# A three-layer graph attention block: layer 3's leaky scores and leaky output by ScalarE's Prelu from PSUM, the raw score row spread, the neighbour clamp one step earlier

**Profiler page.** How to read it: one execution, slowest core, us unless ns; L and a number is a source line. 1 busy time by engine, 2 the same in 40 slices (tenths; PEclk the granted TensorE clock), 3 DMA queues, 4 the chain that set the end, 5 groups by cost and what they waited for, 6 DMA issues and landing times.

```text
span 912.2 us, 16867 instructions
## 1 busy us (share of the span) xinstructions
PE 844.7 (93%) x6240; PEld 790.7 (87%) x6240; DVE 722.7 (79%) x1831; ACT 509.5 (56%) x1141; POOL 372.4 (41%) x380
## 2 busy tenths in 40 slices
PE   3689999999999999999999999999999999999864
PEld 3588999999999999999999999999999999998753
DVE  6756879887878988787897978788798878879533
ACT  4344665747475574746556574756647475653523
POOL 5333544443454434344444444444443434533221
PEclk9799999999999999999999999999999999999977
DMA  7010101111110011111001111110011110000000
GB/s 259 24 47 24 48 1 47 47 47 48 47 47 24 24 48 47 47 48 47 28 23 44 47 47 47 48 47 28 20 47 47 47 47 25 1 1 25 1 23 23
DMA packets 27647, 37.37 MB, mean 41 GB/s; under 512 B 944, under 2 KB 18736, under 8 KB 27568
## 3 DMA queue, kind: packets, MB, share of 16 engines
q1 hardware_dynamic: 27568, 36.31, 12.1%
HBM read 27.92 MB, written 8.39 MB: 40 GB/s over the span
## 4 chain that ended last, share of the span: by engine, by line
PE 71%; DVE 22%; ACT 3%; issue 2%; POOL 1%; DMA 1%; SPq 0%; POOLq 0%; DVEq 0%
PE sums L933 41%; PE proj L899 21%; DVE prob L688 6%; DVE prob L755 4%; PE rows L916 4%; DVE hn L836 3%; DVE z L704 2%; PE rows L908 2%; PE turn L952 2%; PE turn L885 2%; DVE prob L733 1%; DVE elu L715 1%; ACT low_row L490 1%; ACT xl L398 1%; DMA o<-in_L_gnn_att_dst 1%
## 5 line engine op out<-in xcount | busy, mean ns | idle before, releaser
L933 PE MATMUL sums<-y,prob 128*128 128x129 f32 x2048 | 260.7, 280 | 6.4 <-DVE prob L688 5.3
L933 PEld LDWEIGHTS sums<-y,prob 128*128 128x128 f32 x2048 | 244.6, 194 | 15.8 <-DVE prob L688 7.6
L933 PE MATMUL sums<-xl,prob 128*128 128x256 f32 (+1 forms) x1024 | 234.3, 382 | 6.7 <-DVE prob L733 5.0
L688 DVE SCALAR_TENSOR_TENSOR prob<-rows,r,mask 128x512 f32<-128x512 f32 x320 | 223.8, 742 | 1.2 <-PE rows L916 1.0
L933 PEld LDWEIGHTS sums<-xl,prob 128*128 128x128 f32 x1024 | 190.0, 191 | 35.1 <-issue 5.6
L899 PE MATMUL proj<-w,hT 128*128 128x264 f32 (+2 forms) x1152 | 157.0, 292 | 6.4 <-POOL hT L340 6.2
L899 PEld LDWEIGHTS proj<-w,hT 128*128 128x128 f32 x1152 | 146.5, 193 | 9.1 <-POOL hT L340 6.9
L340 POOL TENSOR_TENSOR hT<-whole,hT 128x512 fp32r<-128x512 f32 x64 | 80.2, 1273 | 173.5 <-ACT hT L413 173.5
L398 ACT COPY xl<-proj 128x258 f32<-128x258 f32 (+2 forms) x256 | 95.5, 373 | 86.0 <-PE proj L899 82.1
L349 POOL TENSOR_TENSOR y<-xl,y 128x512 f32<-128x512 f32 x64 | 71.5, 1147 | 134.4 <-ACT y L420 134.4
L340 POOL TENSOR_TENSOR h2T<-whole,h2T 128x512 fp32r<-128x512 f32 x64 | 82.3, 1286 | 81.0 <-ACT h2T L413 81.0
(11 more groups left out here) (80 smaller groups left out, 1030.8 us busy)
## 6 DMA issues: line engine op xcount, KB each, us to landing
adj_in<-in_adj SPq DMA_DIRECT2D x16, 1024.0 KB, 5.0
x_in<-in_x SPq DMA_DIRECT2D x16, 512.0 KB, 3.8
out_x<-o SPq DMA_DIRECT2D x16, 512.0 KB, 2.8
prob<-in_L_gnn_W SPq DMA_DIRECT2D x2, 512.0 KB, 7.2
o<-in_L_gnn_att_src SPq DMA_DIRECT2D x1, 256.0 KB, 4.7
o<-in_L_gnn_att_dst SPq DMA_DIRECT2D x1, 256.0 KB, 6.3
prob<-in_L_gnn_W SPq DMA_DIRECT2D x1, 256.0 KB, 8.6
small<-in_L_gnn_a SPq DMA_DIRECT2D x2, 128.0 KB, 7.9
```

Source lines behind the costliest of these rows:

```text
L688: nc.vector.scalar_tensor_tensor(out=into[:, c, :], in0=rows_b[k][:], scalar=sc.r[:, c, i:i + 1], in1=mask[b.slot][:, c, :], op0=ALU.max, ...
L933: last = nc.tensor.matmul(sums_b[k][:, j * n:(j + 1) * n], weight[:, c, d * P:(d + 1) * P], y(c), start=(c == 0), stop=(c == NC - 1))
```

**Starting point.**

| | before |
|---|---|
| median of 3 runs | 913.82 us (913.32 to 917.29) |
| the profiled execution | 914.34 us, span 912.2 us |
| TensorE matmul busy | 844.7 us (93%) |
| VectorE busy | 722.7 us (79%) |
| ScalarE busy | 509.5 us (56%) |
| GpSimd busy | 372.4 us (41%) |
| mean granted TensorE clock | 0.979 of full speed |
| chain that ended last, by engine | PE 71%, DVE 22%, ACT 3%, issue 2% |

**Task.**

```python
def gat_layer(x, mask, W, a_src, a_dst, bias, concat):      # layers 1 (4 heads) and 2 (1 head)
    xl = (x @ W).reshape(B, N, H, F)
    asrc = einsum('bnhf,hf->bnh', xl, a_src); adst = einsum('bnhf,hf->bnh', xl, a_dst)
    e = leaky_relu(asrc[:, :, None, :] + adst[:, None, :, :], 0.2)
    attn = softmax(where(mask[..., None], e, -1e9), axis=1)
    ...                                                       # sum over sources, + bias

def _L1_gnn_ref(h, W, a, adj):                              # layer 3
    Wh = h @ W
    s_i = Wh @ a[:F_out, 0]; s_j = Wh @ a[F_out:, 0]
    e = _leaky(s_i[:, :, None] + s_j[:, None, :])             # slope 0.2
    e = where(adj > 0, e, -9e15)
    attention = softmax(e, axis=1)                            # over the rows i of a column j
    return _leaky(einsum('bij,bjf->bif', attention, Wh))

h = maximum(layernorm(x), 0)
x = x + layer2(elu(layer1(h)))
h = maximum(layernorm(x), 0)
x = x + _L1_gnn_ref(h, W, a, adj)
```

**Change tried.**

- Layer 3's score row is spread from the raw source scores, as soon as layer 3's last projection is evicted, and after the first of the four layer-1 projections instead of after the second.
- ScalarE makes the leaky scores of each chunk with one Prelu straight from the row bank, with the other score as bias; VectorE's four passes and ScalarE's scaled copy of the row go. The column's largest score is taken out in the exponential, as a bias per partition (`shift3`).
- ScalarE makes the leaky output with a Prelu from PSUM; VectorE's maximum goes.
- VectorE takes layer 1's peak and scores ahead of layer 3's first two masked passes, and computes `keep` and `empty` at the end of the step before, with operations of another form.

```diff
-                                     ACT.Copy, scale=SLOPE).then_inc(small_made, 1)
+                                     ACT.Prelu, alpha=SLOPE).then_inc(sums_free, 1)
...
+            def leaky3(s, c):
+                use, b = ROWS.use(s, "row3")
+                act.wait_ge(rows_full, use + 1)
+                nc.scalar.activation(prob3[:, c, :], rows_b[b][:], ACT.Prelu, bias=xl3[:, c, DIM + 1:DIM + 2],
+                                     alpha=SLOPE).then_inc(leaky_made, 1)
+
             def exps3(s, c):
-                act.wait_ge(expo_made, s.tail.n * NC + (c + 1))
-                nc.scalar.activation(prob3[:, c, :], prob3[:, c, :], ACT.Exp, scale=keep[:, c:c + 1]).then_inc(e3_made, 1)
+                act.wait_ge(leaky_made, s.tail.n * NC + (c + 1))
+                if c == 0:
+                    act.wait_ge(shift3_made, s.tail.n + 1)
+                nc.scalar.activation(prob3[:, c, :], prob3[:, c, :], ACT.Exp, scale=keep[:, c:c + 1],
+                                     bias=shift3[:, c:c + 1]).then_inc(e3_made, 1)
...
# ScalarE's step
                     proj1(s, 1)
                 if s.tail:
-                    use, b = ROWS.use(s, "row3")
-                    act.wait_ge(rows_full, use + 1)
-                    nc.scalar.activation(low_row[:], rows_b[b][:], ACT.Copy, scale=SLOPE).then_inc(low_row_made, 1)
+                    leaky3(s, 0)
                 if s.front:
                     proj1(s, 2)
                 if s.tail:
+                    leaky3(s, 1)
+                if s.front:
+                    proj1(s, 3)
+                if s.tail:
+                    leaky3(s, 2)
+                    leaky3(s, 3)
                     exps3(s, 0)
-                if s.front:
-                    proj1(s, 3)
-                if s.tail:
                     exps3(s, 1)
                     exps3(s, 2)
...
# VectorE: scores3, leaky_sums (gone), neighbours (new)
-                nc.vector.tensor_scalar(sc3.rel[:], xl3[:, :, DIM:DIM + 1], sc3.top[:], None, ALU.subtract
-                                        ).then_inc(reach_made[2], 1)
-                settle(nc.vector.tensor_scalar(low_col[:], xl3[:, :, DIM + 1], sc3.top[:], 0.0, ALU.add, ALU.max))
-                settle(nc.vector.tensor_scalar(low_col[:], low_col[:], -FALL, None, ALU.mult))
+                settle(nc.vector.tensor_scalar(above3[:], xl3[:, :, DIM + 1], sc3.top[:], None, ALU.add))
+                settle(nc.vector.scalar_tensor_tensor(out=largest3[:], in0=above3[:], scalar=SLOPE, in1=above3[:],
+                                                      op0=ALU.mult, op1=ALU.max))
+                nc.vector.scalar_tensor_tensor(out=shift3[:], in0=largest3[:], scalar=-1.0, in1=keep[:],
+                                               op0=ALU.mult, op1=ALU.mult).then_inc(shift3_made, 1)
...
-            def leaky_sums(s, a):
-                use, k = SUMS.use(s, "sum3", a)
-                dve.wait_ge(small_made, s.tail.n * 2 + (a + 1))
-                nc.vector.tensor_tensor(small[:, 2 * a:2 * a + 2, :], small[:, 2 * a:2 * a + 2, :],
-                                        sums_b[k][:].rearrange("p (c f) -> p c f", c=2), ALU.max
-                                        ).then_inc(sums_free, 1)
+            def neighbours(s):
+                n = count[s.back.slot]
+                settle(nc.vector.scalar_tensor_tensor(out=keep[:], in0=n[:], scalar=1.0, in1=n[:],
+                                                      op0=ALU.min, op1=ALU.min))
+                settle(nc.vector.scalar_tensor_tensor(out=empty[:], in0=keep[:], scalar=-1.0, in1=minus_ones[:],
+                                                      op0=ALU.mult, op1=ALU.subtract))
...
# VectorE's step
-                if s.tail:
-                    settle(nc.vector.tensor_scalar(keep[:], count[s.tail.slot][:], 1.0, None, ALU.min))
-                    settle(nc.vector.tensor_scalar(empty[:], keep[:], -1.0, 1.0, ALU.mult, ALU.add))
-                    use, k = ROWS.use(s, "row3")
-                    dve.wait_ge(low_row_made, s.tail.n + 1)
-                    for c in range(NC):
-                        nc.vector.scalar_tensor_tensor(out=prob3[:, c, :], in0=low_row[:], scalar=low_col[:, c:c + 1],
-                                                       in1=rows_b[k][:], op0=ALU.add, op1=ALU.max
-                                                       ).then_inc(expo_made, 1)
+                if s.front:
+                    peak(s, "1", 0, xl1[:, :, WIDE:WIDE + HEADS], sc1)
+                if s.tail:
+                    dve.wait_ge(leaky_made, (s.tail.n + 1) * NC)
                     nc.vector.engine_nop().then_inc(rows_free, 1)
+                if s.front:
+                    scores1(s)
+                if s.tail:
                     weights3(s, 0)
-                if s.front:
-                    peak(s, "1", 0, xl1[:, :, WIDE:WIDE + HEADS], sc1)
-                if s.tail:
                     weights3(s, 1)
-                if s.front:
-                    scores1(s)
-                if s.tail:
                     weights3(s, 2)
...
-                    leaky_sums(s, 0)
-                    leaky_sums(s, 1)
+                    dve.wait_ge(sums_free, SUMS.use(s, "sum3", 1)[0] + 1)
...
                     peak(s, "3", 2, xl3[:, :, DIM:DIM + 1], sc3)
+                    neighbours(s)
                     scores3(s)
...
# TensorE's step
                     proj1(s, 0)
+                if s.tail:
+                    use, _ = PROJ.use(Step(s.t - 1), "proj3", NC - 1)
+                    spread_row(s, "row3", xl3[:, :, DIM:DIM + 1], proj_free, use + 1)
+                if s.front:
                     proj1(s, 1)
-                if s.tail:
-                    spread_row(s, "row3", sc3.rel, reach_made[2], s.tail.n + 1)
-                if s.front:
                     proj1(s, 2)
```

More of the change, by code:

```diff
@@ L189, in gat_block @@
         rz2 = sb("rz2", [P, NC])
-        low_row = sb("low_row", [P, NODES])
-        low_col = sb("low_col", [P, NC])
+        above3 = sb("above3", [P, NC])
+        largest3 = sb("largest3", [P, NC])
+        shift3 = sb("shift3", [P, NC])
         z3 = sb("z3", [P, NC])
@@ L246, in gat_block @@
         elu_made = sem("elu_made")
-        low_row_made = sem("low_row_made")
-        expo_made = sem("expo_made")
+        shift3_made = sem("shift3_made")
+        leaky_made = sem("leaky_made")
         e3_made = sem("e3_made")
         rz3_made = sem("rz3_made")
-        small_made = sem("small_made")
         out_made = sem("out_made")
@@ L435, in elu_turned, with leaky_sums @@
                 turned_hi(s, f"elu{h}", 0, h2T, h)
-            def low_sums(s, a):
+            def leaky_sums(s, a):
                 use, b = SUMS.use(s, "sum3", a)
@@ L493, in step @@
                 if s.tail:
-                    exps3(s, 0)
+                    leaky3(s, 1)
                 if s.front:
@@ L497, in step @@
                 if s.tail:
+                    leaky3(s, 2)
+                    leaky3(s, 3)
+                    exps3(s, 0)
                     exps3(s, 1)
@@ L522, in step @@
                 if s.tail:
-                    low_sums(s, 0)
+                    leaky_sums(s, 0)
                 if s.back:
@@ L526, in step @@
                 if s.tail:
-                    low_sums(s, 1)
+                    leaky_sums(s, 1)
                 if s.back:
@@ L748, in step @@
                     prepare_w2_w3()
-                if s.tail:
-                    settle(nc.vector.tensor_scalar(keep[:], count[s.tail.slot][:], 1.0, None, ALU.min))
-                    settle(nc.vector.tensor_scalar(empty[:], keep[:], -1.0, 1.0, ALU.mult, ALU.add))
-                    use, k = ROWS.use(s, "row3")
-                    dve.wait_ge(low_row_made, s.tail.n + 1)
-                    for c in range(NC):
-                        nc.vector.scalar_tensor_tensor(out=prob3[:, c, :], in0=low_row[:], scalar=low_col[:, c:c + 1],
-                                                       in1=rows_b[k][:], op0=ALU.add, op1=ALU.max
-                                                       ).then_inc(expo_made, 1)
-                    nc.vector.engine_nop().then_inc(rows_free, 1)
-                    weights3(s, 0)
                 if s.front:
@@ L762, in step @@
                 if s.tail:
-                    weights3(s, 1)
+                    dve.wait_ge(leaky_made, (s.tail.n + 1) * NC)
+                    nc.vector.engine_nop().then_inc(rows_free, 1)
                 if s.front:
@@ L766, in step @@
                 if s.tail:
+                    weights3(s, 0)
+                    weights3(s, 1)
                     weights3(s, 2)
```

**Forecast.** TensorE was taken as the bound, busy 51.56 of each 52.60 us step. The sum was 913.8 - 5.5 (full steps) - 2.5 (last two steps) = about 906 us; predicted 905.5 us, range 899 to 911.5.

**Outcome.** New time over old: 1.0282, so slower.

The changed kernel takes 940.45 us (939.51 to 940.86, 4 runs) against 914.08 us (913.32 to 917.29, 4 runs): ratio 1.0282, 95% interval 1.0261 to 1.0303. It is 2.8% slower. The profiled execution took 940.86 us, its span is 939.1 us.

The account below looks back on a forecast made before the run.

Parts of the forecast that it names:

- TensorE bounds the kernel; VectorE's relief frees a 0.65 us wait per step: Before layer 1's peak transposes: TensorE's 0.65 us wait for VectorE's maximum goes in 14 full steps, 9 us.
- TensorE's other waits, 0.22 and 0.17 us a step, stay: TensorE's remaining idle pieces in a step, 0.22 and 0.17 us, were claimed to be unchanged.
- The exponentials come up to 1 us later: On ScalarE, four Prelus of about 0.69 us replace one 0.60 us scaling, delaying the exponentials by up to 1 us.
- ScalarE's later evictions give back 3 to 5 us: Second layer-2 eviction and exponentials, up to 1 us later, cost 0.2 to 0.4 us per step, 3 to 5 us.
- The last two steps save 2 to 3 us: Last two steps, without TensorE work to hide behind: earlier row, one maximum less per output half, shorter score chain; 2 to 3 us.
- a table switch of 1.28 us between Prelu and Exp: ScalarE pays 1.28 us per switch, up to six a step; 14 x 2.6 us, about 950 us; chance of slower 0.08.

**Why the prediction was wrong.**

The prediction gave 905.5 us (899 to 911.5) and the kernel took 940.45 us, slower where faster was forecast.

**The main cause.** In each full step the change lets VectorE's four diagonal maxima, which put the diagonal into the mask (128x128, bf16, mask and identity both in SBUF), start 1.7 us after GpSimd's four scalings of y instead of 0.35 us before them. Three of the four then wait for GpSimd, one after another, instead of one, and the group takes 3.02 us instead of 1.47 us. The last of layer 3's four masked passes (each multiplies a chunk's exponentials by the mask and adds them up) comes behind them, and TensorE waits 1.9 us (its weight load 2.3 us) in the layer-3 sums. With GpSimd's work held until that pass was through, and nothing else touched, the group took 0.61 us and the kernel 902.5 us instead of 940.5 us. That hold also took the third masked pass out of GpSimd's way (1.60 to 0.73 us). But with the four maxima alone moved into VectorE's idle time, where two masked passes still ran against GpSimd, the kernel took 904.2 us. So it was the maxima. The same hold in the kernel before was worth nothing (914.4 us).

**"TensorE bounds the kernel; VectorE's relief frees a 0.65 us wait per step": right.** That wait was before the transposes of layer 1's peaks, and it is gone in the changed kernel. With GpSimd's work held a full step of the changed kernel takes 51.80 us instead of 52.60 us in the kernel before, 0.80 us less; 14 of them make 11.2 of the 11.8 us between 914.3 and 902.5 us.

**"TensorE's other waits, 0.22 and 0.17 us a step, stay": this step failed.** They stayed, but a new wait of 1.9 us came in front of the last chunk of the layer-3 sums. The forecast followed VectorE only as far as layer 1's peak and the freed busy time. It didn't carry on to the end of the chain that TensorE meets next: peak, the scores' maximum (now waiting up to 1 us for the Prelus), three masked passes, diagonal group, fourth masked pass. The first masked pass used to run ahead of the peak; now it runs behind the scores, and VectorE stands idle 5.8 us before the peak. VectorE works in a fixed order, and three masked passes instead of one now stand between the scores and the diagonal group. Counted from layer 3's peak transposes, the diagonal group starts at 12.5 us (508.13 less 495.66) instead of 10.4 us (490.38 less 479.94), while GpSimd's y starts at 10.7 and 10.8 us. VectorE had fewer microseconds of work and finished the part that mattered 2.9 us later.

**"The exponentials come up to 1 us later": too little.** Layer 3's first exponential starts 7.8 us after layer 3's peak transposes (503.50 less 495.66) instead of 5.1 us (485.07 less 479.94), 2.7 us later. With VectorE's old order put back, the first masked pass, ahead of layer 1's peak, waited for that exponential. TensorE waited 2.5 us for the peak behind it, and the kernel took 940.5 us too. So the old order was no way out.

**The durations were taken as fixed.** The maximum of the diagonal group, 1,085 ns against a median of 218 ns, stood in the trace of the kernel before: one of the four already ended with a GpSimd operation. The section "SBUF: two separate sides" of the Trainium skill's page "SBUF — State Buffer" says that a VectorE operation with two SBUF inputs and a GpSimd operation that reads SBUF exclude each other, and that the later one blocks until the first is done. By that rule the masked passes and diagonal maxima block and the weights read from PSUM don't. The traces agree: the passes with two SBUF inputs took 0.74 us away from GpSimd and 1.3 to 1.6 us beside it, while the 320 weight passes of layers 1 and 2, with one input in PSUM, took 742 ns on average in every run. In the changed kernel 109 of them ran for more than half of their time beside a GpSimd operation, and none took over 752 ns.

**"ScalarE's later evictions give back 3 to 5 us": didn't happen.** The second layer-2 eviction did start later, 4.2 us after TensorE's first layer-2 projection instead of 3.4 us. But the fourth projection, which needs its bank, starts 4.8 us after the first in both kernels: at 493.00 in the kernel before, behind four transposes of a score row, and not at 492.4 as the forecast had it. In the changed kernel too it ran on without a wait. TensorE reached the layer-3 sums 13.8 us after layer 3's peak transposes, against 14.6 us before, so the whole early gain was there when it met the new wait. With the collision removed the kernel took 902.5 us, inside the forecast's range, but with nothing given back on ScalarE.

**"The last two steps save 2 to 3 us": not settled.** Behind TensorE's last sum the profiled executions took 5.9 us before and 5.3 us after, 0.6 us less; the change took a maximum of VectorE out there. From TensorE's last transposes of layer 1 to the end they took 64.9 us before and 62.6 us after. But with GpSimd's y held, which changes nothing in those steps, the kernel before took 63.7 us there and the changed kernel 63.1 us; the granted clock of that stretch was 0.82 in the kernel before and 0.86 in the same kernel with the hold. So the saving lies between 0.5 and 2.3 us, by the pair that is taken.

**The rival that the forecast named, a table switch of 1.28 us between Prelu and Exp on ScalarE (about 950 us), was the wrong one.** The time came near it by another cause. The changed kernel has one table load of 1.28 us in all, at its start, like the kernel before. Prelu on 128x512 from PSUM with a bias pointer took 692 ns, as assumed.

**What to carry to other kernels.**

When work is taken from an engine, follow its order to the next point at which the bounding engine waits for it: here VectorE lost 53 us of busy time and its deadline piece came 2.9 us later in each step. A group of equal instructions whose slowest takes five times its median was a sign of contention here, and a change that shifts it against GpSimd can turn a harmless collision into a wait. Where an operation of GpSimd has slack, it can be held until VectorE's SBUF-to-SBUF work with the nearer deadline is through; two lines of that were worth 38 us in the changed kernel, and nothing in the kernel before (914.4 us), where no such work held TensorE up.

**What the runs showed of the hardware.**

- A short VectorE operation on two SBUF operands that met a running GpSimd operation lasted until that one ended, in these runs. 128x128 maxima in bf16 took 215 ns each with GpSimd held off. In a full step of the changed kernel the four took 871, 1,085, 1,081 and 213 ns: the first three ended 0.08 us after the GpSimd operation beside them, which takes 1.05 us when it isn't held up, and the fourth began when GpSimd's last had ended. GpSimd had its next operation ready each time, so each of the three waited anew.
- It isn't bound to large operands, nor to two of them in SBUF. In the kernel before, the clamp of 128x4 counts, which reads one, ran from 480.90 to 482.15 beside a GpSimd operation that ran from 480.85 to 482.13; alone it takes 0.17 us. In the changed kernel, in another form and at another place, it ran from 495.20 to 495.53 beside one that ended at 495.51.
- GpSimd pays too: its four y operations took 4.06 us with the masked passes out of the way, 4.52 us in the changed kernel, and with two masked passes across them 4.97 us in 13 of the 14 full steps and 5.15 us in the other.
- An Exp of 128x512 with both scale and bias from pointers took 817 ns, against 718 ns with the scale alone.
